# Two small steps of a two-block kernel in other forms, under a new order of all engines' work

### What is the reference?

```python
def _layernorm(x, axis=-1, eps=1e-05):
    m = jnp.mean(x, axis=axis, keepdims=True)
    v = jnp.var(x, axis=axis, keepdims=True)
    return (x - m) / jnp.sqrt(v + eps)
...
    # block 0
    h = _layernorm(x) * (1 + ca) + sa
    x = x + ga * _L0_attn_ref(h, ...)     # conv of 4 taps, silu, softplus, scan over 256 x 16 states
    h = _layernorm(x) * (1 + cb) + sb
    x = x + gb * _L0_ffn_ref(h, ...)      # 8 experts, top 2, and a shared one:
    #     shared = _sigmoid(xf @ shared_gate_w) * shared
    # block 1
    h = _layernorm(x) * (1 + ca) + sa
    x = x + ga * _L1_attn_ref(h, ...)     # conv of 3 taps, scan over 128 x 16 states
    h = _layernorm(x) * (1 + cb) + sb
    x = x + gb * _L1_ffn_ref(h, ...)      # 8 experts, top 2
```

### Which lines change?

1. Norms at positions 1 to 3: VectorE's `shift` (minus mean times `rstd`, one instruction with two inputs for the chunk) goes. VectorE negates the mean with a `tensor_reduce` of one input, which waits only for the statistics, and ScalarE multiplies by `rstd`, one activation of 128x1 for each tile of 128 tokens, just before it normalises.
2. The shared expert's gate: 1 + exp(-v) was one `scalar_tensor_tensor` that read `sg` twice. Now `sg` is two wide, its second column is filled with 1.0 once, and a `tensor_reduce` adds along the row into `sg1`.
3. The tables PLANNED, BANKS and KEEP_WARM are new throughout. At the start, for one, the loads go `first`, `x`, `conv0`, `mods`, `rows`, `x_rest`, `mix0`, `low`, `moe0`, with `blk1` far later; `x_rest` still waits until `conv0` has landed. TensorE does `xs0` of chunk 0 ahead of `gate_rows`. KEEP_WARM goes from 57 to 67 idle matmuls.

```diff
-            small = (("dve", "stats aggr shift"), ("act", "ln_var rstd")) if pos else ...
+            small = (("dve", "stats aggr neg_mean"), ("act", "ln_var rstd shift")) if pos else ...
...
-        "load": (2, 1, 0, 4, 6, 5, 3, 9, 8, 7),
+        "load": (0, 1, 2, 6, 4, 5, 3, 7, 63, 8),
...
-        "gate_rows": (3,),
+        "gate_rows": (5,),
...
-        "xs0": (4, 5, 13, 15, 19, 20, 32, 37),
+        "xs0": (3, 4, 12, 13, 20, 21, 32, 36),
...
-        sg = sb("sg", [P, TILES])
+        sg = sb("sg", [P, TILES, 2])
+        sg1 = sb("sg1", [P, TILES])
...
+                pool.memset(sg[:, :, 1], 1.0).then_inc(s_const, 1)
...
+            def shift_(pos, c):
+                v = tiles_of(*((A1, E1) if pos == 3 else (A0, E0)), c)
+                act.wait_ge(s_neg_mean[pos], c + 1)
+                act.wait_ge(s_rstd[pos], 3 * c + 2)
+                for i in range(v.start, v.stop):
+                    ins = act.activation(shift[:, pos, i:i + 1], neg_mean[:, pos, i:i + 1], ACT.Identity,
+                                         scale=rstd[:, pos, i:i + 1])
+                ins.then_inc(s_rstd[pos], 1)
...
-                if pos:
-                    act.wait_ge(s_shift[pos], c + 1)
-                else:
-                    act.wait_ge(s_rstd[pos], 2 * c + 2)
+                act.wait_ge(s_rstd[pos], 3 * c + 3 if pos else 2 * c + 2)
...
-                    act.activation(sg[:, v], lgs[:, 0, v, 2 * NE], ACT.Exp, scale=-1.0).then_inc(s_ex[f], 1)
+                    act.activation(sg[:, v, 0], lgs[:, 0, v, 2 * NE], ACT.Exp, scale=-1.0).then_inc(s_ex[f], 1)
...
-            def shift_(pos, c):
+            def neg_mean_(pos, c):
                 v = span(pos, c)
-                dve.wait_ge(s_rstd[pos], 2 * c + 2)
-                dve.scalar_tensor_tensor(out=shift[:, pos, v], in0=mean_var[:, pos, v, 0], scalar=-1.0,
-                                         in1=rstd[:, pos, v], op0=ALU.mult, op1=ALU.mult).then_inc(s_shift[pos], 1)
+                dve.wait_ge(s_stats[pos], 2 * c + 2)
+                dve.tensor_reduce(neg_mean[:, pos, v], mean_var[:, pos, v, 0:1], AX.X, ALU.add, negate=True
+                                  ).then_inc(s_neg_mean[pos], 1)
...
                 elif j == 7:
-                    ins = dve.scalar_tensor_tensor(out=sg[:, v], in0=sg[:, v], scalar=1.0, in1=sg[:, v], op0=ALU.add,
-                                                   op1=ALU.max)
+                    ins = dve.tensor_reduce(sg1[:, v], sg[:, v, :], AX.X, ALU.add)
                 else:
                     after(7)
-                    ins = dve.reciprocal(comb0[:, v, NE], sg[:, v])
+                    ins = dve.reciprocal(comb0[:, v, NE], sg1[:, v])
```

More of the change, by code:

```diff
@@ L117, in tasks @@
         for c in range(N1 if pos == 3 else N0):
-            small = (("dve", "stats aggr shift"), ("act", "ln_var rstd")) if pos else (("dve", "stats aggr var_eps"), ("pool", "rstd shift"))
+            small = (("dve", "stats aggr neg_mean"), ("act", "ln_var rstd shift")) if pos else (("dve", "stats aggr var_eps"), ("pool", "rstd shift"))
             for engine, names in small + (("act", "norm hT"), ("pe", "xnT")):
@@ L171 @@
     "sp": {
-        "load": (2, 1, 0, 4, 6, 5, 3, 9, 8, 7),
[9 rows of a table removed]
[L182 to L186, removed]
+        "load": (0, 1, 2, 6, 4, 5, 3, 7, 63, 8),
[9 rows of a table added]
+        "store": (132, 137, 138, 139, 140),
+        "dt_rep1": (86, 88, 95, 97, 99, 102, 96, 103, 112, 113, 110, 111, 119, 122, 121, 125, 133, 136, 128,
+            131),
+        "dtx_rep1": (91, 92, 87, 90, 98, 100, 101, 104, 109, 114, 107, 115, 118, 120, 123, 124, 129, 130,
+            126, 127),
     },
@@ L191 @@
         "diag_d": (5,),
[L192 to L195, removed]
+        "fold_out0": (8,),
+        "fold_moe0": (13,),
+        "w_conv1": (79,),
+        "fold_blk1": (104,),
         "rstd": (2, 4, 7, 10),
[L197 to L206, removed]
+        "shift": (3, 6, 9, 11),
+        "dtx0": (12, 29, 44, 69),
+        "u0": (14, 15, 16, 18, 22, 27, 28, 33, 38, 40, 41, 48, 50, 53, 54, 59, 64, 65, 67, 70, 73, 74, 80,
+            85, 86, 91, 95, 97, 98, 101, 106, 107),
+        "hcv": (19, 23, 25, 26, 30, 31, 35, 36, 42, 43, 45, 47, 55, 56, 60, 61, 66, 68, 77, 78, 81, 83, 87,
+            88, 93, 99, 100, 105, 108, 112, 116, 117),
+        "hcg": (17, 20, 21, 24, 32, 34, 37, 39, 46, 49, 51, 52, 57, 58, 62, 63, 71, 72, 75, 76, 82, 84, 89,
+            90, 94, 96, 102, 103, 109, 110, 114, 115),
+        "dtx1": (92, 111, 129, 142, 143),
+        "u1": (113, 118, 119, 120, 121, 122, 123, 124, 125, 126, 127, 128, 130, 131, 132, 133, 134, 135,
             136, 137, 138, 139, 140, 141, 144, 145, 146, 147, 148, 149, 150, 151, 152, 153, 154, 155, 156,
@@ L211 @@
         "silu_c": (0,),
[L212 to L217, removed]
[14 rows of a table removed]
[L232 to L238, removed]
[7 rows of a table removed]
[L246 to L251, removed]
+        "neg_a": (12,),
+        "low_rank": (11,),
+        "norm": (1, 5, 9, 13, 95, 153, 215, 275, 171, 221, 286, 339, 295, 355, 366, 418, 425),
+        "hT": (2, 10, 36, 50, 98, 159, 223, 280, 173, 224, 289, 341, 297, 356, 374, 419, 427),
+        "ln_var": (89, 142, 210, 268, 164, 216, 279, 333, 288, 351, 363, 413, 421),
+        "rstd": (91, 145, 212, 271, 166, 218, 281, 335, 290, 352, 364, 416, 422),
+        "shift": (92, 150, 213, 273, 168, 219, 283, 337, 293, 354, 365, 417, 424),
[14 rows of a table added]
+        "silu_h": (108, 109, 138, 139, 140, 169, 170, 198, 199, 200, 243, 244, 245, 246, 248, 291, 292, 311,
+            312, 314),
+        "scale0": (128, 148, 155, 186, 208, 209, 247, 261, 269, 303, 321, 324),
+        "xz1": (178, 227, 294, 346, 347),
+        "abs1": (188, 230, 296, 348, 357),
+        "xdbl1": (184, 239, 301, 349, 383),
+        "cmat": (220, 233, 309, 358, 362),
[7 rows of a table added]
+        "scale": (340, 384, 391, 407, 408, 426, 428, 431),
+        "softexp0": (7, 45, 70, 129),
+        "softln0": (8, 46, 71, 134),
+        "ex": (102, 167, 238, 287, 305, 361, 385, 420, 429),
+        "softexp1": (194, 234, 300, 350, 359),
+        "softln1": (197, 237, 302, 353, 360),
     },
@@ L256 @@
         "mods_a": (5,),
[L257 to L268, removed]
[20 rows of a table removed]
-        "scale": (328, 352, 353, 377, 382, 414, 416, 425),
-        "route": (88, 89, 90, 92, 93, 94, 97, 98, 101, 143, 144, 146, 149, 151, 152, 153, 157, 162, 209,
[3 rows of a table removed]
+        "mods_b": (17,),
+        "gates": (14,),
+        "stats": (1, 6, 8, 11, 78, 128, 193, 254, 144, 201, 264, 314, 272, 333, 340, 392, 413),
+        "aggr": (2, 7, 9, 13, 79, 129, 194, 255, 145, 202, 265, 315, 274, 334, 341, 394, 414),
+        "var_eps": (3, 10, 12, 15),
+        "neg_mean": (81, 131, 196, 256, 148, 204, 268, 317, 283, 335, 347, 396, 416),
+        "dt0": (16, 41, 68, 120),
+        "ygate0": (70, 121, 184, 246),
+        "residual0": (75, 126, 190, 252),
+        "shared": (136, 191, 241, 306),
+        "residual_moe0": (143, 200, 263, 313),
+        "product": (18, 24, 31, 35, 38, 45, 49, 52, 58, 62, 67, 74, 82, 91, 101, 106, 113, 118, 127, 135,
[20 rows of a table added]
+        "scale": (319, 352, 353, 377, 381, 415, 417, 425),
+        "route": (88, 89, 90, 92, 93, 96, 98, 99, 107, 146, 147, 150, 151, 152, 153, 156, 164, 166, 212,
[3 rows of a table added]
     },
@@ L297 @@
         "mods_a": (1,),
-        "mods_b": (12,),
-        "gate_rows": (3,),
-        "low_rank": (14,),
-        "xnT": (2, 8, 17, 22, 33, 57, 86, 115, 64, 89, 120, 147, 125, 158, 163, 190, 200),
-        "xs0": (4, 5, 13, 15, 19, 20, 32, 37),
-        "zs0": (9, 10, 27, 28),
-        "xdbl0": (6, 16, 24, 40),
-        "dtpre0": (7, 18, 25, 43),
-        "out0": (31, 51, 77, 109),
-        "spread_b": (11, 26, 44, 71),
[9 rows of a table removed]
-        "cmat": (87, 94, 127, 165, 175),
-        "out1": (118, 144, 157, 182, 193),
-        "combT1": (143, 164, 177, 196, 207),
-        "bias1": (154, 167, 184, 199, 209),
-        "sums1": (111, 116, 135, 140, 148, 155, 174, 180, 187, 191),
-        "expert1": (145, 146, 161, 162, 170, 171, 178, 179, 181, 183, 194, 195, 197, 198, 204, 205),
-        "combine": (156, 159, 168, 172, 173, 176, 185, 186, 188, 189, 201, 202, 206, 208, 210, 211),
-        "logits": (35, 60, 90, 117, 128, 160, 166, 192, 203),
+        "mods_b": (11,),
+        "gate_rows": (5,),
+        "low_rank": (9,),
+        "xnT": (2, 8, 17, 19, 34, 58, 87, 116, 65, 88, 121, 147, 125, 156, 165, 191, 200),
+        "xs0": (3, 4, 12, 13, 20, 21, 32, 36),
+        "zs0": (14, 15, 27, 28),
+        "xdbl0": (6, 16, 24, 40),
+        "dtpre0": (7, 18, 25, 42),
+        "out0": (31, 49, 78, 109),
+        "spread_b": (10, 26, 43, 70),
[9 rows of a table added]
+        "cmat": (86, 92, 130, 157, 158),
+        "out1": (117, 146, 155, 182, 192),
+        "combT1": (143, 166, 176, 196, 206),
+        "bias1": (160, 170, 184, 198, 209),
```

(36 more changed lines are left out.)

### What did one profiled run look like?

How to read it: one execution, slowest core, us unless ns; L and a number is a source line. 1 busy time by engine, 2 the same in 40 slices (tenths; PEclk the granted TensorE clock), 3 DMA queues, 4 the chain that set the end, 5 groups by cost and what they waited for, 6 DMA issues and landing times.

```text
span 263.4 us, 5200 instructions; the slowest of 8 cores (255.4 to 263.4 us)
## 1 busy us (share of the span) xinstructions
PE 216.0 (82%) x1508; PEld 163.6 (62%) x1508; DVE 211.8 (80%) x503; ACT 208.8 (79%) x548; POOL 184.9 (70%) x182
## 2 busy tenths in 40 slices
PE   7697847976639897787788697987999799999996
PEld 7576636653636575764658575875677476656765
DVE  3271099888998899999999998898869987898842
ACT  1239499898837698998998889799999998987561
POOL 6048499999969778998899899973545632966100
PEclk9679995999985899999999979999999999999999
DMA  6994941493003656850000202530044006250001
GB/s 156 290 207 121 268 109 26 100 268 78 0 0 83 155 151 167 207 126 4 1 12 2 74 26 52 130 75 0 2 117 127 1 6 188 64 122 1 24 0 51
DMA packets 20813, 23.65 MB, mean 90 GB/s; under 512 B 2440, under 2 KB 18352, under 8 KB 20656
## 3 DMA queue, kind: packets, MB, share of 16 engines
q1 hardware_dynamic: 20784, 23.31, 34.1%
HBM read 10.00 MB, written 0.72 MB: 41 GB/s over the span
## 4 chain that ended last, share of the span: by engine, by line
ACT 24%; PE 22%; DVE 16%; issue 12%; DMA 11%; SPq 8%; POOL 5%; DVEq 0%; ACTq 0%; POOLq 0%
DVE h L1296 7%; SPq L697 6%; POOL u L903 4%; ACT da L1042 4%; ACT da0g L1042 4%; DMA dt_rep<-dt 4%; PE mm L1741 3%; PE mm L1524 3%; DMA sums<-in_mods 3%; DVE shift L1246 3%; ACT L921 2%; PE mm L1750 2%; DMA rep<-ddx 2%; PE mm L1679 2%; PE mm L1641 2%
## 5 line engine op out<-in xcount | busy, mean ns | idle before, releaser
L878 POOL TENSOR_TENSOR sums<-h,c_rep 128x512 f32<-128x512 f32 x64 | 80.3, 1282 | 9.0 <-DVE h L1296 6.1
L860 POOL TENSOR_TENSOR u<-b_sb,dtx_rep 128x512 f32<-128x512 f32 x32 | 40.6, 1285 | 6.2 <-DMA dtx_rep<-dtx 3.5
L1296 DVE TENSOR_TENSOR_SCAN h<-da,carry,u 128x256 f32<-128x256 f32 x48 | 33.3, 732 | 1.2 <-ACT carry L1159 0.8
L1296 DVE TENSOR_TENSOR_SCAN h<-da0g,carry,u 128x256 f32<-128x256 f32 x48 | 33.2, 730 | 0.8 <-issue 0.5
L1042 ACT ACTIVATE da<-dt_rep,pack_mix 128x256 f32<-128x256 f32 x64 | 28.8, 497 | 4.3 <-DMA dt_rep<-dt 4.3
L1042 ACT ACTIVATE da0g<-dt_rep,pack_mix 128x256 f32<-128x256 f32 x64 | 28.4, 464 | 2.6 <-DVE h L1296 2.5
L903 POOL TENSOR_TENSOR u<-rep 128x256 f32<-128x256 f32 (+1 forms) x24 | 21.8, 923 | 11.5 <-DVE sums L1313 5.7
L1276 DVE TENSOR_TENSOR u<-dtx_rep,b_rep 128x512 f32<-128x512 f32 x32 | 21.9, 686 | 9.7 <-DMA dtx_rep<-dtx 8.8
L903 POOL TENSOR_TENSOR u<-dtx_rep,dt_rep 128x512 f32<-128x512 f32 x16 | 20.5, 1304 | 11.7 <-DVE sums L1313 10.3
L1641 PE MATMUL mm<-hB,pack_moe 128*128 128x256 f32 x80 | 21.6, 405 | 1.8 <-ACT c_mat L1148 0.8
L1656 PE MATMUL mm<-pack_moe,h_act 128*128 128x128 f32 x144 | 19.9, 282 | 3.7 <-ACT h_act L1085 2.2
(11 more groups left out here) (171 smaller groups left out, 520.9 us busy)
## 6 DMA issues: line engine op xcount, KB each, us to landing
dt_rep<-dt SPq DMA_DIRECT2D x32, 128.0 KB, 2.7
dtx_rep<-dtx SPq DMA_DIRECT2D x32, 128.0 KB, 3.1
c_rep<-rows SPq DMA_DIRECT2D x4, 512.0 KB, 5.4
dt_rep<-ddx SPq DMA_DIRECT2D x16, 128.0 KB, 2.6
pack_moe<-in_moe SPq DMA_DIRECT2D x1, 1216.0 KB, 10.0
b_sb<-rows SPq DMA_DIRECT2D x4, 256.0 KB, 4.1
rep<-ddx SPq DMA_DIRECT2D x16, 64.0 KB, 2.1
dtx_rep<-rows SPq DMA_DIRECT2D x2, 512.0 KB, 4.2
```

Source lines behind the costliest of these rows:

```text
L860: pool.tensor_tensor(u1[:, p % UP, :, 0:n], by_two(b_sb[:, c % 2, 0:2 * n], n), dtx_rep[:, c % 2, n * k:n * k + n].unsqueeze(1).to_broadca ...
L878: pool.tensor_tensor(sums0[:, by, p % SP0, :, 0:n], h[:, by, p % HP, :, 0:n], v, ALU.mult).then_inc(s_hc[by], 1)
L1296: ins = dve.tensor_tensor_scan(h[:, by, p % HP, i, 0:n], decay, step, carry0[:, by, ring, i:i + 1] if c else 0.0, ALU.mult, ALU.add)
```

### What were the times without the change?

| what | value |
|---|---|
| time, median of 3 runs (lowest to highest) | 269.01 us (265.85 to 338.8) |
| profiled execution: its time; its span | 265.23 us; 263.4 us |
| busy, of that span: TensorE, VectorE, ScalarE, GpSimd | 216.0, 211.8, 208.8, 184.9 us |
| chain that ended last: ScalarE, TensorE, VectorE, issue, DMA, SyncE's queue, GpSimd | 24, 22, 16, 12, 11, 8, 5% |
| of that chain, VectorE's `shift` (L1246) | 2.6% |
| load of the pack `mix0` (319 KB), issue to landing | 7.9 us |
| load of the pack `blk1` (716 KB) | issued at 10.45 us |

### What happened to the run time?

The edit saved 4.1% of the run time.

| | before | after |
|---|---|---|
| time, median (lowest to highest) | 268.06 us (265.85 to 338.8, 4 runs) | 256.52 us (255.79 to 261.14, 4 runs) |
| ratio after to before, 95% interval | | 0.9587 (0.9487 to 0.9687) |
| spans of the cores in the profiled execution | 255.4 to 263.4 us | 252.3 to 254.2 us |

The account below looks back on a forecast made before the run. No engine alone was taken to bound the kernel; the cost of handoffs along the chain counted. From about 265.8 us, less 3 for the norms, less 1.7 at the start: 261.0 us, between 254.5 and 266.5.

Parts of the forecast that it names:

- a wait inside the instruction, not work: VectorE's old shift, 791 ns in the mean, mostly waits; with reduces VectorE takes back some 9 us net.
- 4 to 5 us off the chain, a third of it given back: 3 us: Norms on the chain: VectorE's 6.9 us shift goes, ScalarE's shifts add about 2 us; other limits take back a third.
- ScalarE's shifts at about 0.2 us each: Norms: 24 ScalarE shifts replace VectorE's, 4.8 us busy, about 2 us of it on the chain.
- the gate rows move behind the first convolution, 1.5 to 2 us: Start: TensorE's 2.08 us of gate rows move behind the first convolution, worth 1.5 to 2 us unless mix0's later load interferes.
- nothing, with 4 us of spread: Rest of the new order: no gain counted, with a spread of some 4 us.
- The way to the slower side: ScalarE's added 4.8 us and late mix0 delay decays and first scans, new gaps open: about 271 us; slower by over 2%: 0.10.

### Why was the prediction right, and where it was off?

The prediction forecast 261.0 us, 254.5 to 266.5, and faster by over 2% as the likeliest case; 256.52 us is in the range, at its fast side. The direction came out for the main reason that it gave, with sizes that were off: the sum took off 4.7 us, and the slowest core's span fell by 9.2 us. That the time still lies in the range is owed to the width of the range, not to the sum.

**The main cause.** VectorE's tiny instructions with two inputs in SBUF stood held while GpSimd worked (they ended only when an instruction of GpSimd had ended), and GpSimd then starved. With only the two-input forms put back into the kernel after, at the same places and with the same waits, it took 1.0107 of the time before instead of 0.9587, and the median core went from 253.8 to 264.9 us. The negation took 929 ns in the mean instead of 141 ns, and the stretch between GpSimd's first and last product with C, in which GpSimd has 123.7 us of work, went from 124.7 to 133.9 us. The Trainium skill, page "SBUF — State Buffer", section "Who interferes with whom", states as much: a VectorE instruction with two SBUF inputs contends with a GpSimd instruction that reads SBUF, `tensor_reduce` on trn2 never does, and the loser blocks fully. By that rule the reduces should never be held, and the traces agree: of the 136 reduces on the eight cores none took over 0.16 us, while of the 136 two-input instructions before 80 took over 0.25 us, each of them ending within 0.03 us after a GpSimd instruction. The longest hold shown of the kernel before ended only after three GpSimd instructions in a row (3.63 us), and that of the run with two inputs back after five (5.15 us).

**The forms need the new order, and the order needs the forms.** The new forms in the old order took 0.9878 of the time before (0.9736 to 1.0021), the new order with VectorE's two inputs put back took 1.0107, and both together 0.9587. With the forms and the late load of block 1's weights, but the rest of the order as it was (and the first spread of C later), the kernel took 0.996. So the gains can't be added up.

**The late load.** In the new order the late load of block 1's weights is worth 4.3 us of the median core: with it put back early, ScalarE's first decay came at 30.1 us instead of 26.1 us, and the spans were 256.0 to 258.9 us instead of 252.3 to 254.2 us. The first chunk's small write of rows, on which the first spreads wait, then took 5.7 to 9.0 us to land instead of 1.7 to 4.2 us.

**The step "a wait inside the instruction, not work" was right.** VectorE's busy time fell by 8.5 us against the 9 us forecast.

**The step "4 to 5 us off the chain, a third of it given back: 3 us" was about right for the old order and too small for the new one.** With the forms alone in the old order, that stretch of GpSimd's fell by 4.5 us, 3.1 us came back behind it, and 2.0 us reached the end of the median core. In the new order, putting the two inputs back cost 11.1 us. What the sum left out is that a held VectorE takes GpSimd with it: after a hold of 3.63 us GpSimd stood idle for 2.66 us more, after one of 5.15 us for 4.91 us. That a denser queue of GpSimd makes the holds longer and dearer fits these two cases, but was not tested by itself. The sum left out the cores too: the metric takes the slowest, and the cores' spread fell from 8.0 to 1.9 us, which is 2.6 of the 9.2 us. The holds alone don't make that spread: with the forms alone in the old order the spans still ran from 253.1 to 262.0 us.

**The term "ScalarE's shifts at about 0.2 us each" was too small.** The 24 of them took 289 ns each in the mean, 5.8 us of busy time by the records (they overlap), against 4.8 us forecast; the exponential beside them, with a constant for its scale, took 200 ns.

**The step "the gate rows move behind the first convolution, 1.5 to 2 us" came out in its number, but only half for its reason.** In the median of the cores the first convolution starts at 11.4 us instead of 13.1 us, 1.7 us earlier. (With only the new forms, and the start as before, it started at 12.5 us, so the figure is good to about half a us.) Before, its input `hA` was ready at 12.2 us, and TensorE began 0.9 us later, behind the gate rows; after, it begins 0.15 us behind `hA`. So the gate rows held it for about 0.8 us. The other 1.0 us comes from `hA` itself, ready at 11.2 us, which the prediction didn't have; that the number fits is in part luck. The convolution is also faster once it runs, for TensorE's granted clock is higher. Before, the clock stood at the lower level, 1.2 GHz, from 10 to 14 us on six of the eight cores, and the convolution took 4.3 to 5.5 us. After, five cores have the full 2.4 GHz there and take 3.7 us; on the other three the clock falls while it runs (0.68 in the mean) and it takes 5.4 us. TensorE had stood idle ahead of it for 1.8 to 2.9 us on the five, and for 2.0 to 3.4 us on the three. Five idle matmuls now stand ahead of the transpose, where there was one; whether they did it wasn't tried.

**The term "nothing, with 4 us of spread" for the rest of the order was mis-sized: it hid an interaction.** The kernel after with the early load put back and the kernel before with the new forms have nearly the same median span, 258.1 and 258.4 us, so beside an early load no gain of the rest of the order is seen. What it does is let the late load pay. In the old order the late load gained nothing (1.0051), because it won 1.3 us at the start, and the folding of these weights (GpSimd multiplies the gates into them) put 3.6 us of work into GpSimd's full stretch. In the new order the same folding stands in that stretch, and GpSimd's gaps there are down to 1.0 us. With forms and late load in both, the order is worth the step from 0.996 to 0.9587.

**The way to the slower side didn't come about.** ScalarE's added work and the later `mix0` held nothing up at the start that shows: the first product that needs `mix0` started at 16.80 us, 0.15 us after the silu ahead of it had ended.

Open: why the time behind GpSimd's last product with C gets 2 to 3 us longer with the new forms (95.0 to 98.1 us in the old order). VectorE's reduces are hardly the reason, for with only VectorE's two inputs put back it was 97.6 us, against 96.8 us in the kernel after. ScalarE's added 5.8 us is a candidate; no run isolated it.

### What carries over to other kernels?

Look for tiny VectorE instructions whose minimum and maximum lie far apart, and lay GpSimd's timeline beside them: if they end together with a GpSimd instruction, give them one input or another engine, however little work they are. Price such a hold by what the blocked engine feeds, not by its length, and look at all cores, since holds differ from core to core and the slowest counts. Compare a start on all cores too: the slowest core before and the slowest after are not the same one. Before work is moved to free the start, ask which engine fills the stretch that it moves into: the same late load was worth nothing in one order and 4.3 us in the other.

### What was unexpected of the hardware?

- A hold can span several GpSimd instructions: 5.15 us until GpSimd had run out of ready work, with no turn for VectorE between two of them.
- One input does not always save an instruction. A `tensor_scalar` from SBUF to SBUF of three elements for each partition took 604 to 612 ns on the eight cores of the kernel before, and 2382 to 2404 ns in the kernel after. There, on core 2 (VectorE, then GpSimd):

```profile
23.82 2.39 DVE L1206 TENSOR_SCALAR mods<-mods 128x3 f32<-128x3 f32 x1
```

```profile
23.56 2.63 POOL L819 TENSOR_TENSOR pack_moe<-pack_moe,gates 128x1152 f32<-128x1152 f32 x1
```

  It ended at 26.21 us, GpSimd's instruction at 26.19 us. The Trainium skill, page "SBUF — State Buffer", section "Who interferes with whom", counts `tensor_scalar` among the operations that can take the shared pair of ports; the two rows fit that. The `tensor_reduce` instructions were never held: 141 and 144 ns in the mean.
- A write of 32 KB took 5.7 to 9.0 us to land behind 716 KB of another load, and 1.7 to 4.2 us without it (eight cores each).
